# Retention stage: attention product with values stationary, group norm in turned layout, norm and output product one round later

### Which function is being tuned?

```python
scores = jnp.einsum('bthd,bshd->bths', q, k) / jnp.sqrt(jnp.asarray(hd, x.dtype))
scores = scores * dm[None, :, None, :]
scores = jnp.where(causal[None, :, None, :], scores, -jnp.inf)
ret = jax.nn.softmax(scores, axis=-1)
r_out = jnp.einsum('bths,bshd->bthd', ret, v)
mu = r_out.mean(-1, keepdims=True)
var = r_out.var(-1, keepdims=True)
g = (r_out - mu) / jnp.sqrt(var + eps)          # group norm over the 16 of a head
r_out = g.reshape(Bn, Tn, Dm) * re_gnw + re_gnb
retentive_out = r_out @ re_Wo.T + re_bo
...
linear_out = (num / den).reshape(Bn, Tn, Dm) @ la_Wo.T + la_bo
...
fused = wgt[:, 0, None, None] * liquid_out + wgt[:, 1, None, None] * retentive_out + wgt[:, 2, None, None] * linear_out
mu = fused.mean(-1, keepdims=True)
var = fused.var(-1, keepdims=True)
out = (fused - mu) / jnp.sqrt(var + eps) * ln_w + ln_b
```

### What was edited?

The values become the stationary operand: `Vp` holds them twice, once with the odd heads of each pair zeroed and once with the even ones, so that 32 columns of it, a pair of heads, are one weight tile. The turned probabilities move, 246 or 123 columns at a time, and the result has features on partitions. The row sums come from the same kind of product with a mask of ones (`mk`). The products go to 32 output partitions each, four side by side. Centring and the mean of squares over a head become products with 128x128 matrices (`cen`, `bmean`); the root, the reciprocal and the scaling run over 128x246. The norm's root, its scaling and the output product of round j - 2 run in loop step j, one step later than before; the linear branch of round j runs in step j. Each pass has 19 loop steps on VectorE and ScalarE in place of 18. `q2` and `k2` have one buffer in place of two.

```diff
+        mk = st.sb("mk", [HT, 2, D])
+        Vp = [st.sb(f"Vp{k}", [HT, 2, 2, D]) for k in range(2)]
...
+        PT = st.sb("PT", [HT, NH, 3, HT])
+        bmean = st.sb("bmean", [D, D])
+        cen = st.sb("cen", [D, D])
+        raw = st.sb("raw", [D, T])
+        es = st.sb("es", [D, T])
+        co = st.sb("co", [D, T])
+        sq = st.sb("sq", [D, T])
+        rs = st.sb("rs", [D, T])
+        gn = st.sb("gn", [D, T])
+        linT = [st.sb(f"linT{k}", [D, T]) for k in range(3)]
...
+                own(V.memset(mk[:], 0.0))
+                for a in range(2):
+                    own(V.memset(mk[:, a, :].rearrange("p (r a d) -> p a r d", a=2, d=HD)[:, a], 1.0))
...
+                own(V.tensor_scalar(bmean[:], bm[:], 1.0 / HD, None, ALU.mult))
+                own(V.tensor_tensor(cen[:], c.ident[:], bmean[:], ALU.subtract))
...
-        for j in range(G + 1):
-            front, mid = j < G, j >= 1
-            order += [("S", j, 0), ("S", j, 1)] * front + [("K", j - 1)] * mid + [("S", j, 2), ("S", j, 3)] * front
-            order += [("N", j - 1), ("T", j - 1, 0), ("T", j - 1, 1), ("T", j - 1, 2), ("P", j - 1)] * mid
-            order += [("Q", j + 1), ("V", j + 1), ("L", j + 1)] * (j + 1 < G)
-            order += [("X", j - 1), ("O", j - 1)] * mid
+        for j in range(G + 2):
+            front, mid, late = j < G, 1 <= j <= G, j >= 2
+            order += [("S", j, 0), ("S", j, 1)] * front + [("W", j - 2)] * late
+            order += [("T", j - 1, q) for q in range(3)] * mid + [("K", j), ("S", j, 2), ("S", j, 3), ("N", j)] * front
+            order += [("P", j - 1)] * mid + [("O", j - 2)] * late
+            order += [("Q", j + 1), ("V", j + 1), ("L", j + 1)] * (j + 1 < G) + [("C", j)] * (front or mid)
...
-                        for hd in range(NH):
-                            for sh in range(f + 1):
-                                ins = mm(p[0:HT, f, hd * HW_:(hd + 1) * HW_], PT[f][:, hd, sh, :], V1[j % 2][:, sh, hd, :], sh == 0, sh == f)
+                    for k, (par, sh) in enumerate(((0, 0), (0, 1), (1, 1), (1, 0))):
+                        t = slice(sh * HT, T)
+                        for a, left in ((0, Vp[j % 2][:, sh, par]), (1, mk[:, par])):
+                            for r in range(QH):
+                                b = slice(32 * r, 32 * r + 32)
+                                right = PT[:, 2 * r + par, 2, :] if sh else PT[:, 2 * r + par, 0:2, :].rearrange("p f t -> p (f t)")
+                                ins = mm(p[b, a, t], left[:, b], right, k == 0, k == 3)
...
+                def centre(j):
+                    p = free("C", j)
+                    if j < G:
+                        pe.wait_ge(s_dd, dve_upto("N", j))
+                        for f in range(2):
+                            ins = nc.tensor.transpose(p[:, 1, f * HT:(f + 1) * HT], lin[:, f, :], c.ident[0:HT, 0:HT])
+                    if j:
+                        pe.wait_ge(s_da, act_upto("P", j - 1))
+                        ins = mm(p[:, 0, 0:T], cen[:], raw[:])
+                    ins.then_inc(s_g, 1)
+
+                def variance(j):
+                    p = free("W", j)
+                    pe.wait_ge(s_vr, j + 1)
+                    mm(p[:, 0, 0:T], bmean[:], sq[:]).then_inc(s_g, 1)
+
+                def outs(j):
+                    p = free("O", j)
                     pe.wait_ge(s_gr, j + 1)
                     for f in range(2):
-                        ins = nc.tensor.transpose(p[:, 0, f * HT:(f + 1) * HT], co[:, f].rearrange("p h d -> p (h d)"), c.ident[0:HT, 0:HT])
+                        o, t = p[0:HT, 0, f * D:(f + 1) * D], slice(f * HT, (f + 1) * HT)
+                        mm(o, lqs[:, t], w[:, WOUT, :], True, False)
+                        mm(o, linT[j % 3][:, t], w[:, LO, :], False, False)
+                        ins = mm(o, gn[:, t], w[:, RO, :], False, True)
                     ins.then_inc(s_g, 1)
 
...
-                    V.tensor_copy(V1[j % 2][:, :, :, 0:HD], p[0:HT, 0, 0:2 * D].rearrange("p (f h d) -> p f h d", f=2, h=NH))
+                    four = [HT, 2, 2, D]
+                    V.tensor_tensor(Vp[j % 2][:], p[0:HT, 0, 0:2 * D].rearrange("p (f d) -> p f d", f=2).unsqueeze(2).to_broadcast(four),
+                                    mk[:, None, :, :].to_broadcast(four), ALU.mult)
...
-                def centred(j):
-                    p = slot("P", j)
-                    dve.wait_ge(s_g, at["P", j] + 1)
-                    pv = p[0:HT, :, 0:NH * HW_].rearrange("p f (h d) -> p f h d", h=NH)
-                    own(V.tensor_reduce(mu[:], pv[:, :, :, 0:HD], AX.X, ALU.add))
-                    own(V.tensor_scalar(mu[:], mu[:], 1.0 / HD, None, ALU.mult))
-                    own(V.tensor_scalar(es[:], pv[:, :, :, HD], EPS ** 0.5, None, ALU.mult))
-                    own(V.tensor_tensor(es[:], es[:], es[:], ALU.mult))
-                    V.tensor_tensor(co[:], pv[:, :, :, 0:HD], mu[:].unsqueeze(3).to_broadcast([HT, 2, NH, HD]), ALU.subtract).then_inc(s_dd, 1)
-
                 def varied(j):
-                    dve.wait_ge(s_sq, j + 1)
-                    own(V.tensor_reduce(gm[:], sq[:], AX.X, ALU.add))
-                    V.scalar_tensor_tensor(gm[:], gm[:], 1.0 / HD, es[:], ALU.mult, ALU.add).then_inc(s_vr, 1)
+                    dve.wait_ge(s_da, act_upto("C", j + 1))
+                    V.tensor_tensor(sq[:], sq[:], es[:], ALU.add).then_inc(s_vr, 1)
 
                 def normed(j):
-                    dve.wait_ge(s_sd, j + 1)
-                    own(V.reciprocal(gm[:], gm[:]))
-                    V.tensor_tensor(co[:], co[:], gm[:].unsqueeze(3).to_broadcast([HT, 2, NH, HD]), ALU.mult).then_inc(s_gr, 1)
-
-                def liquid(j):
-                    if j == 0:
-                        dve.wait_ge(s_lq, 32)
-                    else:
-                        dve.wait_ge(s_g, at["O", j - 1] + 1)
-                    V.tensor_scalar(lqs[:], lq[:, j, :], mw[:, j, 0:1], None, ALU.mult).then_inc(s_li, 1)
+                    V.tensor_scalar(lqs[:], lq[:, j, :], mw[:, j, 0:1], None, ALU.mult).then_inc(s_own, 1)
+                    own.n += 1
+                    dve.wait_ge(s_da, act_upto("W", j))
+                    own(V.reciprocal(rs[:], rs[:]))
+                    V.scalar_tensor_tensor(gn[:], co[:], mw[:, j, 1:2], rs[:], ALU.mult, ALU.mult).then_inc(s_gr, 1)
...
+                for j in range(G + 3):
+                    front, late = j < G, 2 <= j <= G + 1
+                    if late:
+                        varied(j - 2)
                     if front:
                         scored(j, 0)
                         scored(j, 1)
                         masked(j, 0)
                         maxed(j, 0)
                         featured(j)
-                    if mid:
-                        summed(j - 1)
+                    if late:
+                        normed(j - 2)
+                    if front:
+                        summed(j)
+                    if j >= 3:
+                        added(j - 3)
                     if front:
                         scored(j, 2)
                         scored(j, 3)
-                    if mid:
-                        divided(j - 1)
-                        liquid(j - 1)
-                    if front:
+                        divided(j)
                         masked(j, 1)
-                    if mid:
-                        centred(j - 1)
+                    if late:
+                        fused(j - 2)
                     if front:
                         maxed(j, 1)
-                    if mid:
-                        varied(j - 1)
                     if j + 1 < G:
                         projected(j + 1)
...
-                def squared(j):
-                    act.wait_ge(s_dd, dve_upto("P", j))
-                    nc.scalar.activation(sq[:], co[:], ACT.Square).then_inc(s_sq, 1)
+                def kept(j):
+                    p = slot("P", j)
+                    act.wait_ge(s_g, at["P", j] + 1)
+                    nc.scalar.activation(raw[:], p[:, 0, 0:T], ACT.Copy)
+                    nc.scalar.activation(es[:], p[:, 1, 0:T], ACT.Square, scale=EPS ** 0.5).then_inc(s_da, 1)
+
+                def centred(j):
+                    p = slot("C", j)
+                    act.wait_ge(s_g, at["C", j] + 1)
+                    if j:
+                        nc.scalar.activation(sq[:], p[:, 0, 0:T], ACT.Square)
+                        ins = nc.scalar.activation(co[:], p[:, 0, 0:T], ACT.Copy)
+                    if j < G:
+                        ins = nc.scalar.activation(linT[j % 3][:], p[:, 1, 0:T], ACT.Copy, scale=mw[:, j, 2:3])
+                    ins.then_inc(s_da, 1)
 
                 def roots(j):
-                    if j >= 2:
-                        act.wait_ge(s_st, j - 1)
-                        if j >= 3:
-                            act.wait_ge(s_y, j - 2)
```

(110 more changed lines are left out.)

### Where does the old version spend its time?

One profiled execution on the slowest core, in us unless ns is written; L12 is line 12 of the kernel. 1 busy time (PEld: TensorE's weight loads), 2 busy tenths in 40 slices (PEclk: granted clock), 3 DMA queues, 4 the chain that ended last, 5 costly groups with the idle time before them and its releaser, 6 DMA issues. The chain is left out here.

```text
span 19781.6 us, 591443 instructions
## 1 busy us (share of the span) xinstructions
PE 13602.8 (69%) x260405; PEld 10804.0 (55%) x260405; DVE 10697.2 (54%) x24932; ACT 6498.9 (33%) x15903; POOL 2272.5 (11%) x1398
## 2 busy tenths in 40 slices
PE   4517767775274888888888666766666665867776
PEld 3414766665252667666766445544555454745554
DVE  6431455555314555555555676767666644445555
ACT  3001234442111566665666211111111111334441
POOL 0058000000363111111111000000000000000001
PEclk9555566665675999999999677766777686977775
DMA  0313300002233111111111222022211234156663
GB/s 22 97 38 45 75 23 17 17 17 70 50 58 91 22 25 26 24 26 25 25 25 25 43 42 41 12 44 42 42 29 23 42 81 118 38 170 179 174 182 71
DMA packets 1836305, 1095.45 MB, mean 55 GB/s; under 512 B 1109402, under 2 KB 1763645, under 8 KB 1816765
## 3 DMA queue, kind: packets, MB, share of 16 engines
q1 hardware_dynamic: 1606323, 999.32, 20.9%
q0 software_dynamic: 227328, 57.19, 2.0%
HBM read 569.43 MB, written 484.53 MB: 53 GB/s over the span
## 5 line engine op out<-in xcount | busy, mean ns | idle before, releaser
L2872 PE MATMUL recur_acc<-recur_U,recur_W 8*32 8x64 f32 (+4 forms) x49152 | 1393.2, 270 | 478.8 <-ACT recur_W L2796 429.0
L2923 DVE TENSOR_TENSOR recur_pr<-recur_K,recur_e 124x64 f32<-124x64 f32 (+60 forms) x1024 | 1284.5, 1254 | 637.5 <-ACT recur_e L2808 492.3
L2872 PEld LDWEIGHTS recur_acc<-recur_U,recur_W 8*32 8x32 f32 (+4 forms) x49152 | 1065.3, 140 | 889.3 <-ACT recur_W L2796 739.1
L2859 PE MATMUL recur_acc<-recur_R,recur_E 128*32 128x64 f32 x62976 | 1195.5, 231 | 203.5 <-issue 191.9
L2928 DVE TENSOR_REDUCE recur_dot<-recur_pr 124x1 f32<-124x64 f32 (+60 forms) x1024 | 1278.8, 1249 | 21.2
L2859 PEld LDWEIGHTS recur_acc<-recur_R,recur_E 128*32 128x32 f32 x62976 | 1062.7, 117 | 308.4 <-issue 253.8
L2844 PE MATMUL recur_wT<-const_ident,recur_w 128*128 128x128 f32 (+15 forms) x1536 | 477.0, 373 | 1082.7 <-DVE recur_w L2930 1080.1
L2796 ACT ACTIVATE recur_W<-recur_wT 128x256 f32<-128x256 f32 (+16 forms) x1024 | 335.0, 327 | 2586.8 <-PE recur_wT L2844 2583.9
L2469 ACT ACTIVATE delta_B0l<-delta_pS 64x256 f32<-64x256 f32 x1968 | 743.4, 378 | 868.5 <-PE delta_pS L2369 850.6
L2469 ACT ACTIVATE delta_B1l<-delta_pS 64x256 f32<-64x256 f32 x1968 | 743.7, 378 | 704.1 <-PE delta_pS L2369 683.4
L2844 PEld LDWEIGHTS recur_wT<-const_ident,recur_w 128*128 128x128 f32 (+15 forms) x1536 | 168.2, 143 | 1251.2 <-DVE recur_w L2930 912.3
(11 more groups left out here) (613 smaller groups left out, 34773.6 us busy)
## 6 DMA issues: line engine op xcount, KB each, us to landing
scr<-rel_BD SPq DMA_DIRECT2D x128, 1288.0 KB
rel_sc<-scr SPq DMA_DIRECT2D x128, 861.0 KB
xnT<-ln_xT SPq DMA_DIRECT2D x64, 492.0 KB, 3.0
kr<-delta_QK SPq DMA_DIRECT2D x492, 64.0 KB, 2.3
ur<-delta_Uf SPq DMA_DIRECT2D x492, 64.0 KB, 2.2
zz<-delta_Z SPq DMA_DIRECT2D x492, 64.0 KB, 2.2
recur_K<-kr SPq DMA_DIRECT2D x64, 448.0 KB
recur_H<-zz SPq DMA_DIRECT2D x64, 448.0 KB
```

The costliest lines, as they stand in the source:

```text
L2859: nc.tensor.matmul(acc[a][32 * q:32 * q + 32, 0:FD], E[a][:, EQ * q + 32 * j:EQ * q + 32 * j + 32], R[a][:, m, :], start=(j == 0), stop=False)
L2872: ins = nc.tensor.matmul(acc[a][32 * q:32 * q + 32, 0:FD], W[a][0:8 * k, b, 160 * q + 32 * j:160 * q + 32 * j + 32], U[a][0:8 * k, 2 * (t ...
L2923: V.tensor_tensor(pr[0:cp, 0:n, :], K[a][0:cp, r0:r0 + n, :], e[a][0:cp, None, :].to_broadcast([cp, n, FD]), ALU.mult).then_inc(s_own[a], 1)
```

### How long did it take before?

| what | value |
|---|---|
| median of 3 runs | 19773.57 us |
| the profiled execution: own time, span | 19783.35 us, 19781.6 us |
| stretch of the 64 rounds | 2530 to 4725 us, 2195 us |
| TensorE busy in it | 1615.74 us |
| weight loads busy in it | 1450.54 us |
| VectorE busy in it | 1209.23 us |
| ScalarE busy in it | 900.20 us |
| granted TensorE clock in it | 0.66 of full speed |

### Faster or slower?

Change in run time: -2.9%.

| | before | after |
|---|---|---|
| time, median | 19771.93 us (4 runs) | 19199.97 us (4 runs, 19190.56 to 19221.5) |
| ratio, 95% interval | | 0.9709, 0.9697 to 0.9721 |
| profiled execution: own time, span | 19783.35, 19781.6 us | 19198.4, 19196.6 us |
| loop of 64 rounds: first issue of the load of x to last issue of the store | 2191.8 us | 1606.7 us |
| a round, median (mean) of 60 intervals inside passes | 32.64 (31.73) us | 22.20 (21.01) us |

What follows compares the result with a forecast made beforehand. TensorE's queue with its waits was taken to bound the stage: 2.6 us of work and 3.6 of waits saved, 6.2 us x 64 = 397 us, less about 8 us per pass of drain: 365 us, so 19,400 us, range 19,220 to 19,570.

Steps and rivals of the forecast that it cites:

- The first term: TensorE in the 64-round loop: busy time falls by 2.6 us a round.
- the second: TensorE's waits in the loop: 3.6 of 7 us a round come back, less about 8 us per pass for drain.
- What bounds the stage: The 64-round stage: TensorE's queue with its waits bounds it, about 25 us busy and 7 us waiting of 32.66 a round.
- The attention product at 5 us a round in place of 9.20: Attention product on TensorE: 5 us, taken between about 6.3 (scores) and 3.5 (recurrence's products); 4.2 us less a round.
- Products that keep their shape and count: Unchanged TensorE products, such as the projections behind the attention product: the forecast had no term for any change in their time.
- The new products at 2.0 us: Two new 246-column products on TensorE: add 2.0 us a round, priced as the two projections' 1.99.
- VectorE level: VectorE per round: stays level, 2.6 us of small group-norm operations leave and a reciprocal over 246 columns arrives.
- the reciprocal at 1.8 us: New reciprocal over 246 columns on VectorE: an estimated 1.8 us, from 158 ns at 2 and 253 ns at 16 elements.
- 3.6 us of waits back a round: TensorE's queue: waits for variance, root and turned output leave, a new one opens; 3.6 of 7 us come back.
- the forecast one from centring to variance: TensorE's queue: a new wait opens from centring to variance, not sized by itself, within the 3.6 us net.
- The longer drain at 8 us a pass: End of each of 4 loop passes: a longer drain costs about 8 us per pass.
- The rival, column groups that do not overlap (20,590 us): Attention product: 64 records at 0.5 and 0.25 us make 24 us, about 20,590 us in all; slower overall given 0.05.

### Why was the prediction wrong?

The direction was right, the size was not: 365 us were summed up, 572 measured, 20 us outside the range. The main cause of the gain is the form of the attention product. With the old form alone put back into the new kernel the ratio to the kernel before went from 0.9709 to 0.9874, about 326 of the 572 us, and at least 188 of these are TensorE's clock: when the old form moved 128 columns behind each weight load in place of 17, 7.5 times the columns, the ratio fell to 0.9779.

The sum had TensorE's busy time fall by 2.6 us a round, 166 us over the loop of 64 rounds, and its idle time by 3.6 us a round less 8 us a pass, 198 us. Measured were 524 us (1615.74 to 1091.64) and 61 us (576 to 515). The first term was far too small and the second too large, so that the total came nearer than its parts: that much was luck.

- **What bounds the stage.** TensorE's queue with its waits was named, and for the kernel before this held: of the 585 us that the loop got shorter, 524 are TensorE's busy time. In the kernel after VectorE is busy for longer (1246.32 us of the loop) than TensorE (1091.64), and TensorE's longest wait, 202.9 us for the variance's input, is for VectorE.
- **The attention product at 5 us a round in place of 9.20: mis-sized.** It takes 2.7 us, 173.58 in the loop in place of 523.97, and 9.20 was a long round, as 523.97 us are 8.2 a round; so it gained 5.5 us where 4.2 were summed. The estimate lay between a price from scores that ran at clock 0.50 (16 records of 246 columns in 2.03 us; by that, 64 records, half of them half as long, make 6.1 us and not 6.3) and 3.5 us from another stage. Four products on neighbouring 32-partition outputs overlap fully here: 8 records of 246 columns in 0.42 us, where one projection's 2 take about as long (its 4 start 0.83 us before the next group). That is close to four at once. The kernel before ran the same tile shape in its relative-attention stage, at the same 0.41 us for 8 and at clock 1.00; that row would have priced the term.
- **Products that keep their shape and count: priced at their old time. This is the step that failed.** The sum held nothing for them. The projections behind the attention product took 5.40 us at clock 0.50 before and about 2.7 after at 1.00; summed by groups over the loop, projections and output products fell from 590 to 403 us, 2.9 us a round, and the linear branch's products from 167 to 113.5 us, 0.8 us a round. The profile had the warning: a product with TensorE busy for 9.26 of 9.30 us and a granted clock of 0.55. With the same weight loads and 128 columns the clock was 1.00 through the product and behind it. The trace's busy time does not tell the two apart: TensorE was busy for 9.26 of 9.30 us with 17 columns and for all of the 5.48 us with 128. The runs show that the product loses the clock with 17 columns (0.55 to 0.84 over it in the 64 rounds of the kernel before; 0.55 to 0.99 with the old form alone in the new order) and keeps 1.00 in every round with 128. They do not show why.
- **The new products at 2.0 us, VectorE level, the reciprocal at 1.8 us: held.** The products take 72.1 and 37.3 us over 64 rounds, 1.7 us a round; the reciprocal 1.69 us; VectorE 1209 us before, 1246 after. ScalarE gained 0.3 us a round (901.48 to 920.32 us), not 1.3.
- **3.6 us of waits back a round: too much.** TensorE's idle time inside the 60 intervals between rounds of a pass fell from 7.14 to 5.68 us, by 1.5. The waits for the normed values and the turned output, 150.6 and 64.2 us in the loop, are gone, and the one for the linear branch's `ret_kvx` fell from 201.1 to 39.2. In their place came the forecast one from centring to variance, 202.9 us or 3.2 a round, and one for the next round's keys (`ret_KT`) grew from 29.5 to 112.7. The delay itself is worth about what was put down: with norm and output product back in their own step a round took 25.60 us in place of 22.20.
- **The longer drain at 8 us a pass: too little.** The loop less 64 mean rounds is 161 us before and 262 after, 25 us a pass. The delay explains only 30 of the 101 us (without it 232 are left). The trace shows a new wait that was not summed: TensorE stands for the keys' features (`ret_k`) once at the start of each pass, 70.8 us in the four, and never for them in the kernel before. There the linear branch ran a step later, behind the next round's projections. Within that wait VectorE stands 18.4 us for the liquid rows' load, and several of its operations took much longer while GpSimd worked: the one that makes `ret_k` 4.72 us beside a GpSimd operation of 4.62 us, and 0.42 us in a later round; the addition of the mask 3.44 us beside two of 3.63 and 4.45 us, and 1.17 us in a later round. No run takes this wait out alone.
- **The rival, column groups that do not overlap (20,590 us), did not come:** the 8 records in 0.42 us show the overlap. (With the drain, which it leaves out, its sum comes to about 20,625 us.)

The parts do not add up: with old product and no delay the ratio was 0.9924, so what remains of the change, the norm in turned layout among it, brings about 150 us; the delay brings 99 us on top of that with the old product and 190 with the new one. In the trace of that kernel the old product takes 434.7 us in the loop in place of 524.0, at a mean clock over that time of 0.78 in place of 0.63, so the clock has a part in the 150 us too. Which of the remaining edits raises it there was not tried.

### What carries over to other kernels?

Before pricing a change on TensorE, read the granted clock of each stretch. Here 48 full weight loads with 17 moving columns each kept TensorE busy for 9.26 of 9.30 us and still lost the clock, for themselves (0.55) and for what followed (0.50); swapping the operands, so that the long side moves, gained twice: 2.7 us in place of 8.2 a round for the product, and in the rounds shown about 2.7 in place of 5.40 for the projections behind it, at 1.00 in place of 0.50. Look also for the new operation's tile shape elsewhere in the same trace, at the clock it will have.

### What was not expected of the hardware?

More streaming made the kernel faster: 128 moving columns in place of 17 behind the same 3072 weight loads saved about 150 us in the kernel before and 188 us in the new order. Weight loads slowed with the clock, too: inside the old product 9 took 0.86 us at 1.00 and 41 took 8.20 us at 0.50. All 48, of 123 columns, took 9.30 us at a mean clock of 0.55 and 5.48 us at 1.00 with 128 columns moved; with 17 moved as before, 48 of 128 columns took 5.92 us at 0.90.
